# Second attention: one 32-bit product of probabilities and latent values in place of three split ones, two heads on two column halves

**Profiler page.** The page is one execution under the profiler, slowest core; times in us unless marked ns, Lnnn a source line. Parts: engine busy times, 40 slices in busy tenths (PEclk is TensorE's granted clock), DMA queues, the critical chain, the costliest instruction groups (busy, mean ns, idle before and its releaser), DMA issues. The chain is left out here.

```text
span 1401.2 us, 22401 instructions
## 1 busy us (share of the span) xinstructions
PE 1259.0 (90%) x7932; PEld 1092.4 (78%) x7934; DVE 996.8 (71%) x2700; ACT 752.3 (54%) x1958; POOL 469.7 (34%) x602
## 2 busy tenths in 40 slices
PE   2699956999969999979998999999899599999998
PEld 1566624888858988978988988889898488888887
DVE  7699978344558889878788887888877545445444
ACT  1478724333337777746766577666675433333332
POOL 2211125322216544433454254434542112222221
PEclk8799977899979999989999999999999899999999
DMA  7000001122120100000010010000000133333331
GB/s 290 1 1 1 1 8 43 43 80 91 45 77 2 39 1 1 1 1 31 1 38 31 1 39 1 31 1 2 1 1 1 57 124 106 111 122 110 106 105 57
DMA packets 18943, 63.28 MB, mean 45 GB/s; under 512 B 2888, under 2 KB 4488, under 8 KB 17168
## 3 DMA queue, kind: packets, MB, share of 16 engines
q1 hardware_dynamic: 18832, 61.85, 12.7%
HBM read 60.63 MB, written 1.21 MB: 44 GB/s over the span
## 5 line engine op out<-in xcount | busy, mean ns | idle before, releaser
L1032 POOL TENSOR_TENSOR f_w_lo<-f_stage,f_w_hi 128x768 fp32r<-128x768 f32 x49 | 90.8, 1855 | 319.8 <-ACT f_w_hi L1058 319.8
L1512 POOL TENSOR_TENSOR ga_prob<-ga_prob,ga_rinv 128x128 f32<-128x128 f32 (+1 forms) x256 | 120.2, 507 | 176.6 <-DVE ga_rinv L1656 176.6
L1192 DVE TENSOR_TENSOR f_silu_weighted<-bank,f_wb 128x512 f32<-128x512 f32 x96 | 66.4, 691 | 136.1 <-ACT bank L1088 126.2
L84 PE MATMUL bank<-f_h_hi,f_w_hi 128*128 128x512 f32 x392 | 155.6, 397 | 0.0
L86 PE MATMUL bank<-f_h_hi,f_w_lo 128*128 128x512 f32 x392 | 155.5, 397 | 0.0
L85 PE MATMUL bank<-f_h_lo,f_w_hi 128*128 128x512 f32 x392 | 154.6, 395 | 0.0
L1096 ACT ACTIVATE f_act_hi<-bank 128x512 fp32r<-128x512 f32 x98 | 58.6, 598 | 163.5 <-DVE bank L1196 163.5
L1198 DVE TENSOR_TENSOR f_act_lo<-bank,f_act_hi 128x512 fp32r<-128x512 f32 x98 | 67.7, 691 | 72.6 <-ACT f_act_hi L1096 72.6
L84 PE MATMUL bank<-f_w_hi,f_act_hi 128*128 128x256 f32 x392 | 110.8, 283 | 2.7 <-DVE f_act_lo L1198 2.7
L1577 ACT ACTIVATE ga_prob<-ga_prob,ga_nmax 128x128 f32<-128x128 f32 (+1 forms) x256 | 112.6, 446 | 0.9 <-DVE ga_nmax L91 0.9
L86 PE MATMUL bank<-f_w_hi,f_act_lo 128*128 128x256 f32 x392 | 111.2, 284 | 0.0
(11 more groups left out here) (347 smaller groups left out, 4105.0 us busy)
## 6 DMA issues: line engine op xcount, KB each, us to landing
f_wb<-f_w_rows SPq DMA_DIRECT2D x40, 512.0 KB, 4.1
f_stage<-in_f_weights SPq DMA_DIRECT2D x49, 384.0 KB, 3.1
ga_stage_w<-in_ga_w SPq DMA_DIRECT2D x4, 1280.0 KB, 5.6
ga_stage_wo<-in_ga_wo SPq DMA_DIRECT2D x4, 1024.0 KB, 4.9
la_wo<-in_la_wo SPq DMA_DIRECT2D x1, 2048.0 KB, 15.6
x<-in_x SPq DMA_DIRECT2D x1, 1024.0 KB, 5.1
la_ctxT<-in_ctxT SPq DMA_DIRECT2D x1, 1024.0 KB, 7.0
qa_mask<-in_mask SPq DMA_DIRECT2D x1, 1024.0 KB, 10.7
```

Source lines behind the costliest of these rows:

```text
L84: pe.matmul(out, ah, bh, start=start, stop=False, skip_group_check=True)
L1032: pool.tensor_tensor(w_lo[j][:], stage[j][:], w_hi[j][:].bitcast(F32), ALU.subtract).then_inc(s_lo, 1)
L1192: dve.tensor_tensor(sgw[:], GATE[c][:], wb[r % NWB][:, c * CH:(c + 1) * CH], ALU.mult).then_inc(s_sgw, 1)
L1512: pool.tensor_tensor(prob[:, h, cols], prob[:, h, cols], rinv[:, h, t:t + 1].broadcast_to([P, cols.stop - cols.start]), ALU.mult).then_inc ...
```

**Starting point.**

- time, median of 3 runs: 1404.3 us
- profiled execution: its own time: 1402.96 us
- its span: 1401.2 us
- TensorE busy (PE): 1259.0 us, 90%
- weight loads busy (PEld): 1092.4 us, 78%
- VectorE busy (DVE): 996.8 us, 71%
- ScalarE busy (ACT): 752.3 us, 54%
- GpSimd busy (POOL): 469.7 us, 34%
- mean granted TensorE clock: 0.96 of full speed

**Task.**

```python
kv_c = kv @ W_kvc                                   # 64 latent values per key
q_c = q @ W_dq
q_nope = (q_c @ W_uq).reshape(b, lq, H, HD).transpose(0, 2, 1, 3)
k_nope = (kv_c @ W_uk).reshape(b, lk, H, HD)
v = (kv_c @ W_uv).reshape(b, lk, H, HD)
...
scores = (jnp.einsum('bhqd,bkhd->bhqk', q_nope, k_nope) + jnp.einsum('bhqr,bkr->bhqk', q_rope, k_rope)) * scale
scores = jnp.where(good[:, None, :, :], scores, NEG)
attn = jax.nn.softmax(scores, axis=-1)
out = jnp.einsum('bhqk,bkhd->bqhd', attn, v).reshape(b, lq, H * HD)
return out @ W_o
```

**Patch.** The probabilities are no longer split: ScalarE copies each turned tile to `pT` as plain 32-bit values, and VectorE's subtraction is gone. The product takes the latent values straight from `keys`, as plain 32-bit values with 64 columns, and writes 64 rows of the result, rows 0 to 63 for the first head of a pair and rows 64 to 127 for the second, with one matmul per head and half of the keys. The split copies of the values (`vals`), with their zeros, are no longer made; a tile of the same size keeps their place in memory.

```diff
-        self.vals = sb("vals", [P, NT, 2, 3 * KVC], F32R)
+        sb("room", [P, NT, 2, 3 * KVC])
...
-        act.wait_ge(self.s_keyc, 2)
-        for c in (0, 2 * KVC):
-            act.activation(self.vals[:, :, 0, c:c + KVC], self.keys[:, :, 0:KVC], ACT.Copy).then_inc(self.s_vhi, 1)
...
-        pool.memset(self.vals[:, :, :, KVC:2 * KVC].bitcast(F32), 0.0).then_inc(self.s_vlo, 1)
-        pool.wait_ge(self.s_vhi, 2)
-        for c in (0, 2 * KVC):
-            pool.tensor_tensor(self.vals[:, :, 1, c:c + KVC], self.keys[:, :, 0:KVC],
-                               self.vals[:, :, 0, c:c + KVC].bitcast(F32), ALU.subtract).then_inc(self.s_vlo, 1)
...
-        pT_hi, pT_lo = sb("pT_hi", [P, 2, HG, S], F32R), sb("pT_lo", [P, 2, HG, S], F32R)
+        pT = sb("pT", [P, 2, HG, S])
...
-            def pT_high(n, units):
+            def pT_copy(n, units):
                 for u in units:
                     act.wait_ge(s_pT, 4 * n + u + 1)
-                    act.activation(pT_view(pT_hi, u), pT_bank(u), ACT.Copy).then_inc(s_pTh, 1)
+                    act.activation(pT_view(u), pT_bank(u), ACT.Copy).then_inc(s_pTc, 1)
...
-            def pT_low(n, units):
-                for u in units:
-                    dve.wait_ge(s_pTh, 4 * n + u + 1)
-                    dve.tensor_tensor(pT_view(pT_lo, u), pT_bank(u), pT_view(pT_hi, u).bitcast(F32),
-                                      ALU.subtract).then_inc(s_pTl, 1)
...
             def step(cur, nxt, edge, renew):
                 q_low(nxt.n)
-                pT_low(cur.n, range(4))
                 softmaxed(nxt.n)
...
             def attend(g):
                 for p in range(2):
-                    pe.wait_ge(s_pTl, 4 * g.n + 3 + p)
+                    pe.wait_ge(s_pTc, 4 * g.n + 3 + p)
                     for k in range(2):
                         for j in range(2):
-                            v_hi, v_lo = (vals[:, 2 * g.outer + k, a, j * KVC:(j + 2) * KVC] for a in range(2))
-                            h = 2 * p + j
-                            last = split3(pe, oT_bank[:, p, :], (v_hi, v_lo), (pT_hi[:, k, h, :], pT_lo[:, k, h, :]),
-                                          k == 0 and j == 0, k == 1 and j == 1)
+                            last = pe.matmul(oT_bank[j * KVC:(j + 1) * KVC, p, :], keys[:, 2 * g.outer + k, 0:KVC],
+                                             pT[:, k, 2 * p + j, :], start=k == 0, stop=k == 1)
                 last.then_inc(s_o, 1)
```

More of the change, by code:

```diff
@@ L755, in begin @@
             "kv_cT_in_psum", "kv_cT_copied", "keys_in_psum", "keys_copied"))
-        self.s_turn, self.s_vhi, self.s_vlo = sem("keys_turned"), sem("vals_hi_ready"), sem("vals_lo_ready")
+        self.s_turn = sem("keys_turned")
         self.s_qrs, self.s_qrh, self.s_qrl = sem("qr_scaled"), sem("qr_hi_ready"), sem("qr_lo_ready")
@@ L884, in gpsimd_keys @@
         pool.wait_ge(self.s_turn, 7)
-        pool.wait_ge(self.s_vlo, 3)
     def gpsimd_products(self, pool):
@@ L1864, in attentions @@
     nc, x = env.nc, env.x
-    keys, vals, bias, key_cos, key_sin = setup.keys, setup.vals, setup.bias, setup.key_cos, setup.key_sin
+    keys, bias, key_cos, key_sin = setup.keys, setup.bias, setup.key_cos, setup.key_sin
     wa_hi, wa_lo, c_hi, c_lo, w_dq = setup.wa_hi, setup.wa_lo, setup.c_hi, setup.c_lo, setup.w_dq
@@ L1880, in attentions @@
             "scores_in_psum", "max_ready", "exp_ready", "row_inverse_ready", "prob_ready"))
-        s_pT, s_pTh, s_pTl = sem("pT_in_psum"), sem("pT_hi_ready"), sem("pT_lo_ready")
+        s_pT, s_pTc = sem("pT_in_psum"), sem("pT_copied")
         s_o, s_oh, s_ol = sem("oT_in_psum"), sem("oT_hi_ready"), sem("oT_lo_ready")
@@ L1951, in attentions @@
         nmax, rsum, rinv = sb("nmax", [P, 4, 2]), sb("rsum", [P, 4, 2]), sb("rinv", [P, 4, 2])
-        pT_hi, pT_lo = sb("pT_hi", [P, 2, HG, S], F32R), sb("pT_lo", [P, 2, HG, S], F32R)
+        pT = sb("pT", [P, 2, HG, S])
         oT_hi, oT_lo = sb("oT_hi", [P, 2, S], F32R), sb("oT_lo", [P, 2, S], F32R)
-        ahead = GroupedPrep(env, mem, s_add, floor, nc.sbuf_base)
+        ahead = GroupedPrep(env, mem, s_add, floor, nc.sbuf_base + TOK * 8)
         grouped = grouped_attention(env, setup, ahead, s_add)
@@ L1963, in attentions, with pT_view @@
         oT_bank = bank[3][:].rearrange("p (h n) -> p h n", h=2)
-        def pT_view(t, u):
+        def pT_view(u):
             h, p = u // 2, u % 2
-            return t[:, :, 2 * p:2 * p + 2, h * P:(h + 1) * P]
+            return pT[:, :, 2 * p:2 * p + 2, h * P:(h + 1) * P]
         @block.sync
@@ L2043, in softmaxed @@
                 exps(n, (3,))
-                pT_high(n, (0, 1))
+                pT_copy(n, (0, 1))
             def begin(first):
@@ L2053, in step @@
                 q_high(nxt.n)
-                pT_high(cur.n, (2, 3))
+                pT_copy(cur.n, (2, 3))
                 if nxt.n <= NCH:
@@ L2063, in finish @@
                 grouped.copied(act, 2)
-                pT_high(last.n, (2, 3))
+                pT_copy(last.n, (2, 3))
                 grouped.copied(act, 3)
@@ L2146, in step @@
                 q_low(nxt.n)
-                pT_low(cur.n, range(4))
                 softmaxed(nxt.n)
             def finish(last):
-                pT_low(last.n, range(4))
                 grouped.roped(dve, 0)
@@ L2182, in scores @@
                     if u >= 2 and g.n:
-                        pe.wait_ge(s_pTl, 4 * g.n - 5 + u)
+                        pe.wait_ge(s_pTc, 4 * g.n - 5 + u)
                     pe.wait_ge(s_qTl, 2 * g.n + t + 1)
@@ L2245, in step @@
                 if b is not None:
-                    pe.wait_ge(s_pTl, 4 * nxt.n)
+                    pe.wait_ge(s_pTc, 4 * nxt.n)
                     ahead.tensor_turn(pe, b, Y)
```

**After the run.** Faster: a run takes 1.0% less time than it did.

The changed kernel took 1389.58 us (median of 4 runs, 1389.13 to 1391.32) against 1404.67 us before on the same chip: ratio 0.9895, 95% interval 0.9878 to 0.9912, 15 us less. That is little more than 1%, but clear of the noise.

What follows compares the result with a forecast made beforehand. The prediction took TensorE's stream to bound the second attention. 13 us from the product over sixteen groups plus some 3 to 5 us of idle time made about 16 us: 1388 us, range 1383 to 1411 us.

Steps and rivals of the forecast that it cites:

- TensorE's stream bounds the groups: Second attention: it runs on TensorE's clock, busy 173.33 us of 180 us and idle for 6.7 us.
- the unsplit product costs more when its instructions run one behind another: Output product, second attention: sixteen instructions in sequence take 3.65 us per group, 0.8 us more than before.
- that losing side: Column halves do not overlap: 13 us more over sixteen groups, about 6 us idle won back, 1411 us; slower had chance 0.31.
- the column halves overlap: Output product: neighbours on different column halves run together, saving 0.8 us per group, 13 us over sixteen; likelier than not.
- The picture of the overlap: Output product: second head's first instruction runs beside first head's second; sixteen instructions in nine steps of 0.23 us, 2.05 us.
- VectorE's relief exposes no new wait: Softmax in each group: VectorE's removed 2.47 us lets it start earlier, so TensorE's shorter cover should expose no new wait.
- 3 to 5 us of TensorE's idle time would go as well: Second attention: VectorE's earlier softmax also removes some 3 to 5 us of TensorE's 6.7 us idle.
- The size: Whole kernel: about 16 us less, giving 1388 us.
- the preparation of the values is off the path: Preparation of the values: the work taken from it is off the path; no saving was counted for it.

**Why the prediction was right.**

**The main cause.** The kernel became 15 us faster because the product of probabilities and latent values got 1 us shorter on TensorE in each of sixteen groups, its two heads running side by side on the two column halves, and because VectorE, without its subtractions, delivers the softmax early enough for TensorE to use that microsecond. Neither alone was worth more than 2 us: with only VectorE's subtractions removed the kernel took 1405.2 us, with only the short product 1402.2 us, with both 1389.6 us, against 1404 to 1405 us before.

**That TensorE's stream bounds the groups** was right. With VectorE's subtractions alone removed, 2.47 us of its work per group, the time from one group's first score to the next's stayed at 11.66 us. (The prediction read the row maxima as starting 2.5 us after the first scores were issued; the trace has 2.86 us in that group.)

**That the unsplit product costs more when its instructions run one behind another** was right: forecast 3.65 us, measured 3.46 us at full width (16 steps of 0.216 us) against 2.87 us for the split one, and the kernel with the unsplit product at full width took 1413.0 us. The forecast of that losing side, 1411 us, was near by luck: it counted 0.8 us more per group and 6 us of idle time won back, and the runs showed 0.6 us more (a period of 12.25 us against 11.66 us) and none won back: the six waits of TensorE for VectorE's residual sum, most of its idle time, took 5.4 us as before.

**That the column halves overlap**, held for likelier than not, was right and decides the outcome. With both heads on one half, the same sixteen instructions took 3.67 us instead of 1.95 us and the kernel 1418.1 us instead of 1389.6 us.

**The picture of the overlap** was off in both of its terms, and they cancelled for the larger part, which is luck. The prediction let a head's second instruction run beside the other head's first: nine steps of 0.23 us, 2.05 us. The trace has eight full pairs, 0.216 us apart, so 1.73 us. The 0.23 us came from dividing the whole 3.65 us of the first attention's product by its eight instructions, the end of the last one included; their starts lie 0.43 us apart, 0.215 us for half the columns. The other term was left out: a 64-column product has gaps at its ends. Compare two kernels without pairs, each of sixteen steps: from the projection ahead of the product to the end of the one behind it, the one with both heads on one half takes 0.79 + 3.60 + 0.80 = 5.19 us, the one at full width 0.70 + 3.27 + 0.89 = 4.86 us, 0.33 us less. Together 1.73 + 0.33 us are the 2.05 us that had been forecast, and the saving of 0.8 us came out over that stretch: 4.26 us before, 3.47 us after.

The group's period fell by 0.9 us where no wait falls, since part of the gaps comes back before the output product. There TensorE started 0.06 us after VectorE had finished the low part of the result, as if it had been waiting for it, and starts 0.16 us after it in the changed kernel. So the gaps cost less in the period than over that stretch: 12.46 us with both heads on one half, 12.25 us at full width, 0.2 us in place of 0.33 us.

**That VectorE's relief exposes no new wait** was right, and mattered more than the prediction said. The lighter VectorE was named as what keeps TensorE's other work long enough to cover the softmax. With the short product kept and the subtractions put back, the kernel took 1402.2 us, 12.6 us more and most of the gain: TensorE then waited in nearly every group, first for a normalised probability tile and then for the low part of the result.

**That 3 to 5 us of TensorE's idle time would go as well** was the step that failed. It counted part of the 6.7 us as won by VectorE's lighter load, without asking what the waits hang on. Most of the idle time is six waits of TensorE, 5.4 us before and 6.2 us after, before the last transposes of a group, for the residual sum, which stands in VectorE's order behind the next stage's statistics or normalising. The timeline of VectorE in such a group of the changed kernel:

```profile
489.80 0.69 DVE L2098 TENSOR_TENSOR la_oT_lo<-bank,la_oT_hi 128x512 fp32r<-128x512 f32 x1 [0.74 <-ACT la_oT_hi L2022]
...
491.66 0.17 DVE L2085 RECIPROCAL la_rinv<-la_rsum 128x2 f32<-128x2 f32 x1 [0.16 <-ACT la_prob L2012]
491.75 1.77 DVE L1402 TENSOR_SCALAR x<-x,ga_moments,ga_rstd 128x256 f32<-128x256 f32 x2
493.44 0.60 DVE L1407 TENSOR_SCALAR ga_xn<-x,ga_rstd 128x256 f32<-128x256 f32 x2
493.97 0.68 DVE L2103 TENSOR_TENSOR x<-bank,x 128x512 f32<-128x512 f32 x1
```

VectorE first waits for ScalarE, which waits for the product's result (13 times in the loop, 5.3 us in all), and only then comes to this work. That chain hangs on the end of the product and moved with it; the freed time lies earlier, ahead of the maxima. With the preparatory work moved into that earlier place the six waits were gone and the kernel took 1386.3 us, near the 1388 us that had been forecast with them partly gone.

**The size**: forecast 16 us, of which 13 us from the product and some 3 us from idle time; measured 15 us. Fourteen groups gave 12.7 us (170.0 us before, 157.3 us after), 0.9 us each in place of 0.8 us, and the idle time gave nothing. So the total was nearer than its terms. That the preparation of the values is off the path fits, since the first product of the groups starts at 432.2 us before and at 432.6 us after; no run tested it alone.

**What to carry to other kernels.**

When two engines alternate closely in a loop, shorten the one without slack and look at once at the other one, whose work had run hidden behind what was shortened: here a shorter product and a lighter VectorE were worth less than 2 us each and 15 us together. Freed time on an engine that works in order counts only for what stands behind it in that order and waits for nothing else. Two products of 64 columns on the two column halves run side by side, which made the unsplit 32-bit product cheaper here than the three split ones (1.88 us against 2.87 us per group), while at full width it was dearer (3.27 us).

**What the runs showed that was not expected.**

The order of the heads hardly mattered to the product. With both key halves of one head issued before the other head's, four instructions on one half come first, and still the records show eight pairs from the first instruction on (13 to 15 ns apart in the first five, 56 to 58 ns in the last three) and 1.93 us for the product. The profiled execution took 1389.4 us; the three others took some 5 us more, which stays open. Since instructions on one half did not run side by side with both heads on one half (3.67 us), the upper half must have started ahead of earlier instructions of the lower one; the trace does not name the half of a record, so this is inferred and not shown, and whether the chip or the built program put them in that order is open.

A product of 64 columns on one half alone is no faster than one of 128: sixteen instructions in 3.67 us against 3.62 us at full width, and a period 0.2 us longer.
